# Residual additions as identity matmuls in the accumulation group, with ScalarE copying the sums out of PSUM

**Profiler page.** The page is one execution under the profiler, slowest core; times in us unless marked ns, Lnnn a source line. Parts: engine busy times, 40 slices in busy tenths (PEclk is TensorE's granted clock), DMA queues, the critical chain, the costliest instruction groups (busy, mean ns, idle before and its releaser), DMA issues.

```text
span 473.7 us, 8529 instructions
## 1 busy us (share of the span) xinstructions
PE 319.0 (67%) x2799; PEld 236.6 (50%) x2799; DVE 352.7 (74%) x1435; ACT 179.7 (38%) x377; POOL 282.9 (60%) x312
## 2 busy tenths in 40 slices
PE   2388459866957689587949894989498644631452
PEld 2145246644646567465737673767375533531341
DVE  0637330357588998999898789878999889999960
ACT  1012124313434464455344534453455334532330
POOL 4671134348674866687668566856687767855410
PEclk9997576576667876886776578657885866655666
DMA  6110000000000000010100000000000100000011
GB/s 130 34 38 1 0 0 2 1 0 1 1 0 2 12 0 13 7 19 0 18 2 14 0 17 1 15 0 17 1 15 0 18 12 6 12 7 11 15 28 22
DMA packets 25331, 5.88 MB, mean 12 GB/s; under 512 B 19413, under 2 KB 24790, under 8 KB 25304
## 3 DMA queue, kind: packets, MB, share of 16 engines
q1 hardware_dynamic: 23958, 4.10, 5.0%
q0 software_dynamic: 512, 1.05, 0.9%
q10 hardware_dynamic: 834, 0.40, 0.3%
HBM read 3.44 MB, written 2.10 MB: 12 GB/s over the span
## 4 chain that ended last, share of the span: by engine, by line
DVE 46%; PE 28%; POOL 11%; issue 9%; ACT 3%; DMA 2%; DVEq 0%; POOLq 0%; ACTq 0%
DVE ohw L691 8%; DVE best L599 4%; PE pQ L966 4%; DVE best L594 3%; DVE key L748 3%; DVE win L728 3%; POOL keym L384 3%; PE pC L869 2%; PE pS L972 2%; PE pC L868 2%; DVE win L626 2%; DVE ohlb L688 2%; PE pT L981 2%; DVE q_t L645 2%; DVE keylt L603 2%
## 5 line engine op out<-in xcount | busy, mean ns | idle before, releaser
L921 PE MATMUL pT<-ohl,ohw 128*32 128x64 f32 x1024 | 43.9, 345 | 44.1 <-DVE ohw L691 42.8
L384 POOL TENSOR_TENSOR keym<-key,keylt 128x1024 f32<-128x1024 f32 x16 | 42.5, 2655 | 36.2 <-DVE keylt L603 36.2
L921 PEld LDWEIGHTS pT<-ohl,ohw 128*32 128x32 f32 x1024 | 38.8, 160 | 49.1 <-DVE ohw L691 46.0
L371 POOL TENSOR_TENSOR q_rn<-q_ss,mhalf_c 128x16 f32<-128x16 f32 x16 | 47.1, 2941 | 12.0 <-DVE q_ss L647 12.0
L691 DVE SCALAR_TENSOR_TENSOR ohw<-t 128x128 f32<-128x128 f32 x128 | 51.8, 474 | 0.0
L367 POOL TENSOR_TENSOR q_rs<-q_ss,mhalf_c 128x8 f32<-128x8 f32 x16 | 35.4, 2214 | 17.3 <-DVE q_ss L641 17.3
L389 POOL TENSOR_TENSOR q<-q_r,b_sb 128x512 f32<-128x512 f32 x16 | 20.4, 1273 | 40.7 <-DVE q_r L707 40.7
L599 DVE MAX8 best<-keym 128x8 f32<-128x64 f32 x256 | 36.1, 215 | 1.9 <-POOL keym L384 1.9
L1055 ACT ACTIVATE ohl<-ohlb 128x2048 f32<-128x2048 bf16 x16 | 30.5, 1905 | 18.0 <-DVE ohlb L688 18.0
L1012 PE MATMUL pS<-kb,q_nT 64*128 64x128 f32 x256 | 27.5, 377 | 14.1 <-DVE q_r L707 11.2
L594 DVE MAX8 best<-key 128x8 f32<-128x64 f32 x256 | 33.9, 210 | 0.0
(11 more groups left out here) (186 smaller groups left out, 800.1 us busy)
## 6 DMA issues: line engine op xcount, KB each, us to landing
scratch<-sct SPq DMA_DIRECT2D x64, 16.0 KB, 1.9
wacc<-scratch SPq DMA_DIRECT2D x16, 64.0 KB, 1.8
out_dram<-res SPq DMA_DIRECT2D x16, 64.0 KB, 1.6
wqT_sb<-ffn_wqT_dram ACTq DMA_DIRECT2D x1, 256.0 KB
wx_sb<-wx_dram SPq DMA_DIRECT2D x1, 256.0 KB
h_all<-tok_dram,ids_sb POOLq DMA_INDIRECT x16, 2.5
wout_sb<-woutT_dram SPq DMA_DIRECT2D x1, 256.0 KB
wfxT_sb<-wfxT_dram SPq DMA_DIRECT2D x1, 256.0 KB
```

The lines of the kernel that those rows point to most:

```text
L371: G.tensor_tensor(q_rn[:, :], q_ss2[:, :], mhalf_c[:, :], ALU.pow).then_inc(F["rn"], 1)
L384: G.tensor_tensor(keym[:, :, :], key[:, :, :], keylt[:, :, :], ALU.mult).then_inc(S["mask"], 1)
L921: last = T.matmul(pT[32 * j:32 * j + 32, c * GRP * LO:(c + 1) * GRP * LO], ohw[:, first, :, :].rearrange("p h g -> p (h g)"), ohl[:, :, fi ...
```

**Timings so far.**

| | before |
|---|---|
| time, median of 3 | 476.29 us (475.92 to 476.81) |
| span of the profiled execution | 473.7 us |
| VectorE (DVE) busy | 352.7 us, 74% |
| TensorE (PE) matmul busy | 319.0 us, 67% |
| GpSimd (POOL) busy | 282.9 us, 60% |
| ScalarE (ACT) busy | 179.7 us, 38% |
| chain that ended last | DVE 46%, PE 28%, POOL 11%, issue 9%, ACT 3% |

**Reference program.**

```python
h = tok_weight[x]                              # 8 x 256 tokens, D = 128
h = h + attn(layernorm(h))                     # 8 heads; ends in  out_x @ Wout.T + bout
h = h + ffn(layernorm(h))

# ffn, per token and head: q is normalised, s0 and s1 are its 64 + 64 key scores
sc0, ix0 = top_k(s0, 16); sc1, ix1 = top_k(s1, 16)
fs, pos = top_k(sc0[..., :, None] + sc1[..., None, :], 16)
w = softmax(fs)
inner = einsum('bsd,bshkd->bshk', hidden, down[fi])
out = einsum('bshk,bshko->bso', gelu(inner) * w, up[fi])
```

**Modification.** The two functions that add on VectorE go. TensorE adds `h_all` into the open accumulation group with a matmul by the identity, after the bias row in the output projection and ahead of the product in `mix`. ScalarE gets two functions of the same names that copy the sums out of PSUM, at these places of its queue.

```diff
 VectorE
-            def att_residual(b):
-                dv.wait_ge(A["op"], b + 1)
-                hb = h_all[:, ds(b * TPB, TPB), :]
-                V.tensor_tensor(hb, pB[:, 0:TPB * D].rearrange("p (t d) -> p t d", d=D), hb,
-                                ALU.add).then_inc(A["h2"], 1)
-            def result(kk, tm, before):
-                dv.wait_ge(S["mix"], tm + 1)
-                dv.wait_ge(stored[kk], 16 * before)
-                V.tensor_tensor(res[kk][:, :], pA[:, 384:512], h_all[:, ds(tm, 1), :].squeeze(1),
-                                ALU.add).then_inc(S["res"], 1)
...
 TensorE, att_out
-                    last = row_bias(o, BOUT, D)
+                    row_bias(o, BOUT, D, stop=False)
+                    last = T.matmul(o, ident[:, :], h_all[:, ds(b * TPB + k, 1), :].squeeze(1), start=False, stop=True)
 TensorE, mix
-                T.matmul(pA[:, 384:512], actT[:, :], up_sb[:, :], start=True, stop=True).then_inc(S["mix"], 1)
+                T.matmul(pA[:, 384:512], ident[:, :], h_all[:, ds(tm, 1), :].squeeze(1), start=True, stop=False)
+                T.matmul(pA[:, 384:512], actT[:, :], up_sb[:, :], start=False, stop=True).then_inc(S["mix"], 1)
 ScalarE
+            def att_residual(b):
+                ac.wait_ge(A["op"], b + 1)
+                copy(h_all[:, ds(b * TPB, TPB), :], pB[:, 0:TPB * D].rearrange("p (t d) -> p t d", d=D)
+                     ).then_inc(A["h2"], 1)
+
+            def result(kk, tm, before):
+                ac.wait_ge(S["mix"], tm + 1)
+                ac.wait_ge(stored[kk], 16 * before)
+                copy(res[kk][:, :], pA[:, 384:512]).then_inc(S["res"], 1)
...
                 if held_before(i, k):
                     mixed(tm - 1)
+                    result(k, tm - 1, i - 3)
...
                 if mix_on and not held(on):
                     mixed(tm)
+                if att and k == 1:
+                    att_residual(b)
                 if pair_on and q_on:
                     winners(kk, tp)
+                if mix_on and not held(on):
+                    result(kk, tm, i - 3 + k)
                 if sc_on and q_on and k == 1:
                     scattered(ts)
```

More of the change, by code:

```diff
@@ L695, in slot @@
                     att_max(b)
-                if held_before(i, k):
-                    result(k, tm - 1, i - 3)
                 if list_on:
@@ L755, in slot @@
                 if att and k == 1:
-                    att_residual(b)
                     query_stats(b)
@@ L759, in slot @@
                     att_norms(b)
-                if mix_on and k == 0 and not held(on):
-                    result(kk, tm, i - 3 + k)
                 if att and k == 0:
@@ L774, in slot @@
                     next_tokens(i + 1, 0)
-                if mix_on and k == 1 and not held(on):
-                    result(kk, tm, i - 3 + k)
             for i in range(FIRST, LOOP0):
@@ L797, in _, with row_bias @@
             T = nc.tensor
-            def row_bias(o, at, n):
-                return T.matmul(o, pick[:, :], parts[:, at:at + n], start=False, stop=True)
+            def row_bias(o, at, n, stop=True):
+                return T.matmul(o, pick[:, :], parts[:, at:at + n], start=False, stop=stop)
             pe.wait_ge(logit_loads, 16 * len(LOGIT_LOADS))
```

**Outcome.** Run time went up by 2.6%.

| | before | after |
|---|---|---|
| time, median | 476.11 us (4 runs, 473.31 to 476.81) | 485.72 us (4 runs, 485.33 to 487.77) |
| ratio to before, 95% interval | | 1.0265 (1.0216 to 1.0315) |
| span of the profiled execution | 473.7 us | 484.1 us |
| VectorE (DVE) busy | 352.7 us | 345.7 us |
| TensorE (PE) matmul busy | 319.0 us | 330.6 us |

The kernel is 9.6 us slower, although VectorE is busy for 7.0 us less. The profile's shares of the chain that ended last show the shift: DVE has fallen from 46% to 31%, and PE has risen from 28% to 35% and ACT from 3% to 8%.

A forecast was written before the change was run, and what follows sets the result against it. The prediction took VectorE's queue to set the pace where the change acts. Six pairs at 1.5 us plus 1.5 us for two early pairs made about 10.5 us slower: 486.5 us, range 480 to 492, slower given 0.90.

The forecast's parts named there:

- The exponentials wait for the projection, which makes VectorE 2.3 us late in each of six pairs.: Attention copy ahead of wexp on ScalarE: wexp near 324.3, not 320.13; wsum and VectorE behind it about 2.3 us late.
- VectorE sets the pace, and the chain of waits runs along its queue almost without a gap.: Steady part, where the change acts: VectorE bounds the time, and each engine does its work in program order.
- Six pairs lose 1.5 us net each, 9 us.: Six pairs of tiles with winners at the attention residual: plus 1.5 us each, entered in the sum as 6 x 1.5.
- the 1.8 us of the late sum: wsum in six pairs of tiles: about 2.3 us late, less 0.5 us for the add gone from VectorE.
- The two early pairs lose some 0.8 us each, 1.5 us.: Two early pairs without winners there: wait only for the longer projection and extra hop, some 0.8 us each.
- The final additions give a little back.: Final residual: about even in a slot pair's first half; in the second, 0.3 us may be kept per pair.
- The rival, that later waits take up the delay and the freed VectorE time wins, at 472 us.: Late exponentials use up VectorE's later waits; 8 us freed wins, about 472 us; faster by over 0.2% given 0.06.
- the full 8 us: VectorE over the kernel: 0.49 us per tile pair and 0.29 us per final tile removed, some 8 us if nothing else moved.

**Why the prediction was right, and where its terms were off.**

The main cause of the loss is the order on ScalarE. The copy of the attention sum was put ahead of the exponentials of the winners (wexp), so these wait for an output projection that they don't need, and VectorE's sum of them (wsum) waits in turn. In the kernel after, that sum waits for wexp six times, 13.3 us in all; before there was no such wait in that part. With only the two steps exchanged the kernel takes 479.1 us in place of 485.7 us; with nothing but that wait put into the kernel before it takes 483.0 us in place of 475.8 us.

- *The exponentials wait for the projection, which makes VectorE 2.3 us late in each of six pairs.* Right, in mechanism and size: the six waits are 1.90 to 2.35 us. Two parts can be told apart in the pair at 320 to 330 us, where the wait is 2.13 us. With nothing but ScalarE's wait for the projection put into the kernel before, it is 1.07 us. The other 1.1 us or so fit the longer projection and the copy, which now also stand ahead of wexp: from its first product to its last record the projection takes 3.21 us in place of 2.38 us, 0.83 us more where 0.9 us was forecast for its two identity matmuls, and wexp starts 0.31 us behind the start of the copy.
- The Trainium skill says in "PSUM — Partial Sum Buffer", section "Engine vs sequencer instructions", that the queues of ScalarE, VectorE and GpSimd are strict FIFO. The trace agrees: with what it waits for from VectorE finished at 324.27 us, wexp started at 329.21 us, right behind the copy.
- *VectorE sets the pace, and the chain of waits runs along its queue almost without a gap.* True where the change acts, too strong for the rest. In the kernel before the chain ran through wsum, the attention addition and the statistics from 322.0 to 323.9 us; but between 299.3 and 315.6 us it ran through TensorE's matmuls nearly all the time, and VectorE had 46% of it in the whole profile. Waits of VectorE for TensorE could thus grow, and the sum had no term for them.
- *Six pairs lose 1.5 us net each, 9 us.* The term was too small in the profiled executions. From the start of the key build in the second half of the third slot pair to that in the first half of the ninth, a stretch that holds all six, the kernel before takes 251.55 us and the kernel after 262.75 us: 11.2 us more, 1.87 us per pair. The 1.5 us were the 1.8 us of the late sum less 0.3 us for the final addition. In that stretch VectorE's waits for TensorE's sums of squares grew from 7.6 to 9.3 us, and for the attention scores from 4.2 to 5.5 us, 3.0 us together. What lengthened them no run took apart. That the final addition comes off VectorE brought nothing clear beside the change in attention: 486.1 us with the attention half alone, 485.7 us with both.

The starts of the key build in the timeline of the kernel before:

```profile
135.95 1.21 DVE L748 SCALAR_TENSOR_TENSOR key<-y,idx_iota 128x1024 int32<-128x1024 int32 x1
...
387.50 1.33 DVE L748 SCALAR_TENSOR_TENSOR key<-y,idx_iota 128x1024 int32<-128x1024 int32 x1
```

and in that of the kernel after:

```profile
135.66 1.20 DVE L734 SCALAR_TENSOR_TENSOR key<-y,idx_iota 128x1024 int32<-128x1024 int32 x1
...
398.41 1.33 DVE L734 SCALAR_TENSOR_TENSOR key<-y,idx_iota 128x1024 int32<-128x1024 int32 x1
```

- *The two early pairs lose some 0.8 us each, 1.5 us.* This step stays open. The statistics of the first pair do start 0.70 us later (55.83 for 55.13 us), those of the second only 0.31 us (95.98 for 95.67 us), and at the first key build above the kernel after is 0.29 us ahead. The traces show what took the first delay up: the eight matmuls of the next query product, in the kernel before and then in the kernel after.

```profile
76.31 2.08 PE L966 MATMUL pQ<-x2T,wqc 128*128 128x128 f32 x8 [0.48 <-ACT x2T L1055]
...
77.52 1.16 PE L949 MATMUL pQ<-x2T,wqc 128*128 128x128 f32 x8 [0.62 <-ACT x2T L1038]
```

In the kernel before TensorE was then at its lower level (1.2 GHz: a granted clock of 0.50 from 70 to 78 us), in the kernel after at its upper one (2.4 GHz: 1.00 from 76 to 80 us). In all four other kernels these eight took 1.16 us too, so it is this execution of the kernel before that was behind there. That key build starts at 135.66 to 136.66 us in the three kernels with the longer projection and at 134.91 to 135.95 us in the three without it; one execution of each can neither show 1.5 us nor rule it out.

- *The final additions give a little back.* Right by itself, in size: with the attention residual put back and only the final half changed the kernel took 472.8 us, 0.46% (0.07% to 0.85%) or some 2 us less than before, where 0.3 us in each of six pairs was forecast. That it came from the second half of the pairs was not tried. After the last key build above there is 0.5 us less to go than before, which no term foresaw.
- *The rival, that later waits take up the delay and the freed VectorE time wins, at 472 us.* It fell: with only the wait added the kernel was 1.3% (0.83% to 1.77%) slower, so later waits did not take up even the 1 us or so per pair. The 472 us was not worked out either; the full 8 us off the time before would be 468 us.
- The total came out near, 486.5 us forecast for 485.7 us, in part by luck. (The stated terms add up to 10.5 us, which on 476.3 us would be 486.8 us.) The two profiled executions differ by 10.4 us: 11.2 us in the six pairs where 9 was forecast, -0.3 us ahead of them where 1.5 was, and -0.5 us behind them where nothing was. A pair term that was too small was made up for by the others.

The longer projection seems to cost by itself too. With the whole change kept and only the exponentials put ahead of the copy the kernel is still 0.57% (0.22% to 0.91%) slower than before: VectorE gives up an add of 0.5 us per pair and stands idle for 1.1 us ahead of the statistics. That the identity matmuls and the copy are all of this remainder is argued from the trace; no run took one of them away alone, and in that execution the waits for TensorE's sums of squares grew as well, from 7.6 to 12.6 us between 137 and 380 us.

**What to carry to other kernels.**

When work moves to an engine with time to spare, its place in that engine's queue can count for more than its length: look at what stands behind it and who waits for that. Here a 0.4 us copy on an engine that is busy 38% of the time held back exponentials that were ready, by the whole wait in front of the copy. Then look at the chain and not at the busy time: the 0.5 us add that left VectorE was on the path, but the longer projection and the copy that replaced it are on the same path, and even with the exponentials ahead of the copy VectorE stood idle for 1.1 us in the place of that add.

**What the runs showed of the hardware.**

VectorE's comparison `ohlb` and GpSimd's masking `keym` get in each other's way, and which starts first decides which is stretched. The timeline of the kernel before, in two slots:

```profile
212.02 1.23 DVE L688 TENSOR_TENSOR ohlb<-lo_t,lo_iota 128x2048 bf16<-128x2048 bf16 x1
212.04 3.40 POOL L384 TENSOR_TENSOR keym<-key,keylt 128x1024 f32<-128x1024 f32 x1 [1.16 <-DVE keylt L603]
...
235.25 2.35 POOL L384 TENSOR_TENSOR keym<-key,keylt 128x1024 f32<-128x1024 f32 x1 [3.44 <-DVE keylt L603]
235.36 3.32 DVE L688 TENSOR_TENSOR ohlb<-lo_t,lo_iota 128x2048 bf16<-128x2048 bf16 x1
```

With VectorE 0.02 us ahead its instruction takes 1.23 us and GpSimd's 3.40 us; with GpSimd 0.11 us ahead it is 3.32 us and 2.35 us. In each slot the later one is longer by about what the earlier one had still to run. The two overlap in 14 slots of that trace, and in all of them the one that starts first takes its short time (1.21 to 1.23 us for `ohlb`, 2.34 to 2.35 us for `keym`) and the other is stretched (1.43 to 3.37 us, 3.27 to 3.40 us). The Trainium skill, "SBUF — State Buffer", section "SBUF: two separate sides", describes this: a VectorE operation with two SBUF inputs and a GpSimd operation that reads SBUF share a pair of ports, the one that starts first holds it for its whole instruction, and the other blocks. The rows agree with it. Shifts of a tenth of a microsecond can thus move about 2 us between the two engines in a slot, so a small term of a forecast can't be read from one slot alone.
